# Switch stage rewritten around split operands, mixing in split operands, attention maxima over 61 rows

**Trace summary.** One profiled execution on the slowest core, in us unless ns is written; L12 is line 12 of the kernel. 1 busy time (PEld: TensorE's weight loads), 2 busy tenths in 40 slices (PEclk: granted clock), 3 DMA queues, 4 the chain that ended last, 5 costly groups with the idle time before them and its releaser, 6 DMA issues. The chain is left out here.

```text
span 4346.2 us, 86233 instructions
## 1 busy us (share of the span) xinstructions
PE 3810.0 (88%) x26704; PEld 2782.6 (64%) x26704; DVE 2802.8 (64%) x5184; ACT 1910.7 (44%) x3689; POOL 1420.1 (33%) x1788
## 2 busy tenths in 40 slices
PE   8959999999968888879989989998887875999998
PEld 5534444444436776669988877886665654777776
DVE  8968877777745444244434446665676764788887
ACT  4527777777845444354621114443332322333333
POOL 5522222222214333200000002221544543677776
PEclk9969999999979999989999989999999997999999
DMA  6874554445233222132337744444333331111111
GB/s 224 280 183 81 90 90 83 85 84 88 59 105 112 91 95 94 62 107 91 106 119 237 232 157 136 143 143 152 109 101 92 103 96 51 44 53 53 53 53 51
DMA packets 399197, 476.82 MB, mean 110 GB/s; under 512 B 91793, under 2 KB 302353, under 8 KB 397906
## 3 DMA queue, kind: packets, MB, share of 16 engines
q1 hardware_dynamic: 396754, 464.82, 38.0%
q0 software_dynamic: 2176, 8.39, 0.6%
HBM read 269.60 MB, written 201.88 MB: 108 GB/s over the span
## 5 line engine op out<-in xcount | busy, mean ns | idle before, releaser
L706 ACT ACTIVATE at_pt<-at_st 128x512 f32<-128x512 f32 x1152 | 625.3, 596 | 216.0 <-PE at_st L621 201.7
L743 DVE TENSOR_REDUCE at_parts<-at_sm 128x8 f32<-128x1024 f32 x320 | 390.3, 1220 | 151.4 <-PE at_sm L604 98.2
L573 POOL TENSOR_SCALAR_AFFINE_SELECT at_pt<-at_pt 128x256 f32<-128x256 f32 x512 | 198.9, 406 | 717.2 <-ACT at_pt L706 717.2
L621 PEld LDWEIGHTS at_st<-at_qs,at_ks 64*128 64x128 f32 x1536 | 134.9, 191 | 378.6 <-ACT at_pt L706 335.9
L621 PE MATMUL at_st<-at_qs,at_ks 64*128 64x512 f32 (+3 forms) x1536 | 294.1, 421 | 77.0 <-ACT at_pt L706 52.9
L741 DVE TENSOR_REDUCE at_parts<-at_sm 128x2 f32<-128x1024 f32 x256 | 312.4, 1220 | 32.3 <-PE at_sm L597 28.7
L638 PE MATMUL at_o<-at_pt,at_vs 128*32 128x512 f32 (+3 forms) x3072 | 326.8, 514 | 0.7 <-ACT at_nmt L695 0.4
L597 PE MATMUL at_sm<-at_ks,at_qs 48*128 48x128 f32 (+3 forms) x2304 | 274.6, 326 | 42.7 <-DMA at_ks<-s_qk_parts 28.0
L2169 DVE SCALAR_TENSOR_TENSOR rt_acc<-rt_p_r,rt_gt,rt_acc 128x256 f32<-128x256 f32 x512 | 246.9, 482 | 87.1 <-PE rt_p_r L2040 70.1
L597 PEld LDWEIGHTS at_sm<-at_ks,at_qs 48*128 48x128 f32 x2304 | 199.2, 201 | 88.9 <-DVE at_parts L743 43.2
L1974 POOL TENSOR_SCALAR_AFFINE_SELECT rt_asb<-rt_asb 128x512 f32<-128x512 f32 x256 | 153.3, 635 | 311.2 <-ACT rt_asb L2115 311.2
(11 more groups left out here) (235 smaller groups left out, 8359.9 us busy)
## 6 DMA issues: line engine op xcount, KB each, us to landing
s_qk_parts<-pr_part_t SPq DMA_DIRECT2D x64, 512.0 KB, 5.0
s_ec_t<-di_ect SPq DMA_DIRECT2D x64, 512.0 KB, 2.7
mx_ect<-s_ec_t SPq DMA_DIRECT2D x64, 512.0 KB, 3.6
at_qs<-s_qk_parts SPq DMA_DIRECT2D x192, 128.0 KB, 4.2
at_ks<-s_qk_parts SPq DMA_DIRECT2D x192, 128.0 KB, 6.8
s_o_t<-at_ot SPq DMA_DIRECT2D x64, 256.0 KB, 2.2
mx_ot<-s_o_t SPq DMA_DIRECT2D x64, 256.0 KB, 3.8
s_v<-pm_vp SPq DMA_DIRECT2D x64, 256.0 KB, 2.2
```

The lines of the kernel that those rows point to most:

```text
L621: mm = pe.matmul(st[(2 * n + par) % 3][:, at:at + w], ks[u][half(par, 64), r, j * P:j * P + P], qs[u][half(par, 64), r, q0:q0 + w], start= ...
L706: ac.activation(pt[n % NP][:, par], st[(2 * n + par) % 3][:, :], ACT.Exp, scale=DH ** -0.5) \
L743: ve.tensor_reduce(to[:, :, at:at + 3 * step_of + 1:step_of], sm[m % 2][:, :, :].rearrange("p a (x n) -> p a x n", n=P), AX.X, ALU.max).th ...
```

**Timings so far.**

| stretch of the span, us | PE busy | DVE busy | ACT busy | POOL busy | granted clock |
|---|---|---|---|---|---|
| 600 to 900, attention | 272.87 | 231.79 | 221.42 | 73.68 | 0.94 |
| 2288 to 2560, mixing | 272.00 | 132.75 | 39.28 | 5.30 | 1.00 |
| 3640 to 3720, start of the switch | 39.28 | 31.27 | 12.57 | 20.89 | 0.72 |
| 3720 to 4320, switch | 581.15 | 529.65 | 208.96 | 427.11 | 1.00 |

**Task.**

```python
# layer 0 attention: 16 heads of 16
scores = where(causal, -inf, einsum('bqhd,bkhd->bhqk', q, k) * scale); attn = softmax(scores)
# layer 0 soft mixture of experts, 8 experts x 128 slots
combine = softmax(logits.reshape(b, n, e * s), axis=-1)
out = einsum('bmd,bnm->bnd', eo, combine);  x = x + s * silu(out)
# layer 1 feed-forward, the switch: 16 blocks of 64 hidden units, one unit chosen in each block
lr = xf @ m1                                         # 256 -> 64
mask_logits = einsum('bl,lxy->bxy', lr, m2) + mb
quant_mask = argmax(mask_logits, axis=-1)            # the first of equal ones
mid = einsum('ai,aji->aj', xf, w1p[j, quant_mask]);  relu = jax.nn.relu(mid)
res = einsum('aj,aji->ai', relu, w2p[j, quant_mask]) + b2;  x = x + s * silu(res)
```

**Modification.** Attention: the three rows that hold a query's negated maximum stand at row 61 and above instead of 48, and the products for the maxima run over 61 rows of each half. Rows 48 to 60 are zero in the queries.

Mixing: both operands are split into a high part (ScalarE) and a low part (VectorE), and three fp32r products of 258 columns take the place of each fp32 product of 257. The stages behind get larger lags.

Switch: xn comes turned from memory, stored by an earlier stage. m1 stands twice side by side, so that the low rank product gives 128 rows; ScalarE rounds them and VectorE leaves the low parts in the lower 64, for logits of two fp32r products a half. Marks, ramp, candidates and pick are bf16. h is split from PSUM: ScalarE writes the high part, VectorE the low one. The gate product goes from VectorE to GpSimd. The constants are loaded and split separately. The order on VectorE is new.

```diff
@@ attention
-ROWS = 3 * DH
+NM_ROW = 61
-                        mm = pe.matmul(sm[m % 2][:, par, at:at + w], qs[u][half(par, ROWS), r, i * P:i * P + P],
-                                       ks[u][half(par, ROWS), r, k0:k0 + w], start=x == 0 or kind == "rest",
+                        mm = pe.matmul(sm[m % 2][:, par, at:at + w], qs[u][half(par, NM_ROW), r, i * P:i * P + P],
+                                       ks[u][half(par, NM_ROW), r, k0:k0 + w], start=x == 0 or kind == "rest",
@@ mixing
-                    mm = pe.matmul(pc[u][:, 0:D + 1], ect[:, i % 4, m], eos[:, bass.ds(first + m, 1)].rearrange("p a d -> p (a d)"),
-                                   start=m == 0, stop=m == E - 1)
+                    for n, (p, q) in enumerate(((0, 0), (0, 1), (1, 0))):
+                        mm = pe.matmul(pc[u][:, 0:D + 2], ecr[:, u, p, m],
+                                       eor[:, bass.ds(b % 2, 1), q, m].rearrange("p a d -> p (a d)"),
+                                       start=m == 0 and n == 0, stop=m == E - 1 and n == 2)
-            staggered(pe, ALL, [(3, project), (2, turn_back), (1, turn_and_mix)], TILES)
+            staggered(pe, ALL, [(8, project), (7, turn_back), (6, turn_and_mix)], TILES)
+            def ec_keep_hi(t, b, i):
+                u = i % 2
+                ac.wait_ge(*tile_in[i % 4](quarter(b, i) + 1))
+                ac.wait_ge(*mixed(t - 1))
+                ac.activation(ecr[:, u, 0], ect[:, i % 4], ACT.Copy).then_inc(ec_hi.sem, 1)
-            staggered(ac, ALL, [(2, copies)], TILES)
+            staggered(ac, ALL, [(0, eo_keep_hi), (5, ec_keep_hi), (7, copies)], TILES)
+            def ec_keep_lo(t, b, i):
+                u = i % 2
+                ve.wait_ge(*ec_hi(t + 1))
+                ve.tensor_tensor(ecr[:, u, 1], ect[:, i % 4], ecr[:, u, 0], ALU.subtract).then_inc(ec_lo.sem, 1)
-            staggered(ve, ALL, [(3, gate_step), (1, divide)], TILES)
+            staggered(ve, ALL, [(0, eo_keep_lo), (8, gate_step), (5, ec_keep_lo), (6, divide)], TILES)
@@ switch
-        top = ph.sb("top", [P, F])
-        cand = ph.sb("cand", [P, F])
-        mx2 = ph.sb("mx2", [P, BLK])
-        pick = ph.sb("pick", [P, F])
+        top = ph.sb("top", [P, F], BF16)
+        cand = ph.sb("cand", [P, F], BF16)
+        mx2 = ph.sb("mx2", [P, BLK], BF16)
+        pick = ph.sb("pick", [P, F], BF16)
@@ GpSimd
-            staggered(gp, ALL, [(5, scale), (2, rank_top), (1, rest_of_xn), (3, rest_of_h), (5, add_x)])
+            staggered(gp, ALL, [(5, scale), (2, rank_top), (1, rest_of_xn), (5, gate), (5, add_x)])
@@ TensorE
                 for n in range(0, F, 512):
-                    mm = pe.matmul(p_l[:, n:n + 512], lrT[:, u], m2s[:, n:n + 512], start=True, stop=True)
+                    pe.matmul(p_l[:, n:n + 512], lrr[:, u], m2r[:, n:n + 512], start=True, stop=False)
+                    mm = pe.matmul(p_l[:, n:n + 512], lrb[:, u], m2l[:, n:n + 512], start=False, stop=True)
-            staggered(pe, ALL, [(1, turn), (2, hidden), (1, low_rank), (4, result), (3, turn_hidden)])
+            staggered(pe, ALL, [(2, hidden), (1, low_rank), (4, result), (3, turn_hidden)])
@@ ScalarE
-                    ac.activation(hT[:, u, 4 * r:4 * r + 4], p_h[r][:, :, :], ACT.Copy).then_inc(h_copied.sem, 1)
-                ac.wait_ge(*h_copied(2 * t + 2))
-                ac.activation(hr[:, u, 0], hT[:, u], ACT.Copy).then_inc(h_hi.sem, 1)
+                    ac.activation(hr[:, u, 0, 4 * r:4 * r + 4], p_h[r][:, :, :], ACT.Copy).then_inc(h_hi.sem, 1)
@@ VectorE
+            def rest_of_low_rank(t, k, u):
+                ve.wait_ge(*lr_hi(t + 1))
+                ve.tensor_tensor(lrr[Y:2 * Y, u], p_x[Y:2 * Y, 0:P], lrr[Y:2 * Y, u], ALU.subtract).then_inc(lr_lo.sem, 1)
...
+            def rest_of_h(t, k, u):
+                for r in range(2):
+                    ve.wait_ge(*h_hi(2 * t + r + 1))
+                    ve.tensor_tensor(hr[:, u, 1, 4 * r:4 * r + 4], p_h[r][:, :, :], hr[:, u, 0, 4 * r:4 * r + 4],
+                                     ALU.subtract).then_inc(h_lo.sem, 1)
+
             def add_bias(t, k, u):
                 ve.wait_ge(*res_made(t + 1))
-                ve.wait_ge(*sf_done(t - 1))
+                ve.wait_ge(*sg_done(t - 1))
                 ve.tensor_tensor(f[:, u], p_r[:, 0:D], b2s[:, :], ALU.add).then_inc(f_done.sem, 1)
...
-            staggered(ve, ALL, [(2, tops), (5, gate), (2, pass_chosen), (4, add_bias)])
+            staggered(ve, ALL, [(2, tops), (1, rest_of_low_rank), (4, add_bias), (2, pass_chosen), (3, rest_of_h)])
```

More of the change, by code:

```diff
@@ L1331, in mix_and_gate @@
         wo = ph.sb("wo", [P, 2, D])
-        eos = ph.sb("eos", [P, 2 * E, D + 1])
+        eos = ph.sb("eos", [P, 2, E, D + 2])
+        eor = ph.sb("eor", [P, 2, 2, E, D + 2], F32R)
         ect = ph.sb("ect", [P, 4, E, P])
+        ecr = ph.sb("ecr", [P, 2, 2, E, P], F32R)
         ot = ph.sb("ot", [P, 4, G, P])
@@ L1351, in mix_and_gate @@
         passed = ph.sem("passed")
+        eo_hi = ph.event("eo_hi")
+        eo_lo = ph.event("eo_lo")
+        ec_hi = ph.event("ec_hi", credit=8)
+        ec_lo = ph.event("ec_lo", credit=8)
         sig = lambda name, unit=1: ph.event(name, unit, credit=8)
@@ L1396, in _ @@
         def _(gp):
-            gp.memset(eos[:, :, D:D + 1], 1.0).then_inc(ones_set, 1)
+            gp.memset(eos[:, :, :, D:D + 1], 1.0).then_inc(ones_set, 1)
+            gp.memset(eos[:, :, :, D + 1:D + 2], 0.0).then_inc(ones_set, 1)
             for v in range(2):
-                gp.dma_start(eos[:, v * E:v * E + E, 0:D], eo[v].rearrange("e p d -> p e d")).then_inc(eo_in.sem, 16)
+                gp.dma_start(eos[:, v, :, 0:D], eo[v].rearrange("e p d -> p e d")).then_inc(eo_in.sem, 16)
                 gp.wait_ge(*eo_in(v + 1))
@@ L1445, in project, with eo_keep_hi @@
                 mm.then_inc(projected.sem, 1)
-            staggered(pe, ALL, [(3, project), (2, turn_back), (1, turn_and_mix)], TILES)
+            staggered(pe, ALL, [(8, project), (7, turn_back), (6, turn_and_mix)], TILES)
         @block.scalar
         def _(ac):
+            ac.wait_ge(ones_set, 2)
+            def eo_keep_hi(t, b, i):
+                if i == 0:
+                    ac.wait_ge(*eo_in(b + 1))
+                    ac.wait_ge(*mixed(b * TILES - TILES))
+                    v = bass.ds(b % 2, 1)
+                    ac.activation(eor[:, v, 0].rearrange("p a e d -> p (a e) d"), eos[:, v].rearrange("p a e d -> p (a e) d"),
+                                  ACT.Copy).then_inc(eo_hi.sem, 1)
+            def ec_keep_hi(t, b, i):
[3 more added lines that the diff above has]
+                ac.activation(ecr[:, u, 0], ect[:, i % 4], ACT.Copy).then_inc(ec_hi.sem, 1)
             def copies(t, b, i):
@@ L1458, in copies, with eo_keep_lo @@
                 ac.activation(ont[:, u], pn[u][:, :, :], ACT.Copy).then_inc(on_copied.sem, 1)
-            staggered(ac, ALL, [(2, copies)], TILES)
+            staggered(ac, ALL, [(0, eo_keep_hi), (5, ec_keep_hi), (7, copies)], TILES)
         @block.vector
         def _(ve):
+            ve.wait_ge(ones_set, 2)
+            def eo_keep_lo(t, b, i):
+                if i == 0:
+                    v = bass.ds(b % 2, 1)
+                    ve.wait_ge(*eo_hi(b + 1))
+                    ve.tensor_tensor(eor[:, v, 1].rearrange("p a e d -> p (a e) d"), eos[:, v].rearrange("p a e d -> p (a e) d"),
+                                     eor[:, v, 0].rearrange("p a e d -> p (a e) d"), ALU.subtract).then_inc(eo_lo.sem, 1)
+            def ec_keep_lo(t, b, i):
+                u = i % 2
+                ve.wait_ge(*ec_hi(t + 1))
+                ve.tensor_tensor(ecr[:, u, 1], ect[:, i % 4], ecr[:, u, 0], ALU.subtract).then_inc(ec_lo.sem, 1)
             def divide(t, b, i):
@@ L1518, in project_memory @@
         xr = ph.sb("xr", [P, 2, D])
-        xT = ph.sb("xT", [P, 2, 4, P])
+        xT = ph.sb("xT", [P, 4, 4, P])
         mt = ph.sb("mt", [P, 2, 2, 2])
@@ L1580, in project_memory @@
         xn_stored = [sig(f"xn_stored{u}", 16) for u in range(4)]
+        xT_stored = [sig(f"xT_stored{u}", 16) for u in range(4)]
         stored = [sig(f"stored{u}", 16 * 4) for u in range(4)]
@@ L1602, in store_xn, with store_turned @@
                 sp.dma_start(xn_d[t], xn[:, i % 4]).then_inc(xn_stored[i % 4].sem, 16)
+            def store_turned(t, k, i):
+                sp.wait_ge(*turn_copied(t + 1))
+                sp.dma_start(xn_t[t], xT[:, i % 4, 0:2]).then_inc(xT_stored[i % 4].sem, 16)
             def store(t, k, i):
@@ L1723, in turn @@
                 ac.wait_ge(*turned(t + 1))
-                ac.wait_ge(*sc_done(t - 1))
-                ac.activation(xT[:, u], p_t[:, :, :], ACT.Copy).then_inc(turn_copied.sem, 1)
+                ac.wait_ge(*sc_done(t - 3))
+                ac.wait_ge(*xT_stored[i % 4](quarter(k, i)))
+                ac.activation(xT[:, i % 4], p_t[:, :, :], ACT.Copy).then_inc(turn_copied.sem, 1)
                 ac.wait_ge(*g_made(t - 1))
@@ L1787, in project @@
```

(135 more changed lines are left out.)

40 lines of the change are left out of this document (15 added, 25 removed).

**Forecast.** In the switch, a loop through TensorE and VectorE was to set the tile at about 11.0 us. The sum 4354 + 77 + 15 - 32 - 22 - 5 = 4387 us gave a forecast of 4385 us, range 4335 to 4425.

**Outcome.** The edit cost 1.8% of the run time.

The changed kernel took 4434.47 us (median of 4, 4428.27 to 4439.73) against 4353.86 us (median of 4, 4352.31 to 4357.16): ratio 1.0184, 95% interval 1.0166 to 1.0201. Faster was ruled out, and the forecast of 4385 us (4335 to 4425) had the side right and was 49 us too low.

The account below looks back on a forecast made before the run.

Parts of the forecast that it names:

- the term for TensorE's clock: Switch: waiting of 2.4 us a tile may lower TensorE's clock, adding 15 us to the kernel.
- The ring: Switch: TensorE's products and VectorE's bias-to-h work wait on each other, about 11.0 us a tile against 9.8, costing 77 us.
- bf16, the way in which it might have ended faster: Switch: bf16 maximum and pick take half the time, loop 9.8 us a tile, kernel 4300 us; faster 0.24.
- Mixing with split operands: Mixing: twenty-four products of 130 ns replace sixteen passes of 228 ns, saving 0.53 us a tile, 32 us in all.
- the loss at each batch: Mixing: a small loss at each batch, given no separate size, within the 32 us saving.
- The start of the switch: Start of the switch: TensorE no longer waits 32 us for GpSimd's weight split, saving about 22 us.
- Maxima over 61 rows: Attention maxima: 61 rows with the same columns save 0 to 10 us through the clock, taken as 5 us.

**Why the direction was right and the size was not.**

The main cause, stated outright: the rewrite moved the bias addition in front of the pick in VectorE's order. As VectorE runs in order, h of a tile then had to wait for the result product made in the same round, and TensorE's hidden products wait for h, so that work of both engines that had overlapped stood in one ring. With the bias addition put back behind the pick and nothing else, the changed kernel fell from 4434 to 4311.56 us, below the 4352 us of the kernel before; with that one exchange made in the kernel before, it rose from 4352 to 4470.44 us. The forecast had this mechanism and the side right; the size failed at the term for TensorE's clock, 15 us in the forecast and 73 us as measured.

**The ring.** Read from the trace of before as 3.0 + 0.6 + 3.1 us on TensorE and 4.2 us on VectorE with handovers, it was forecast as 11.0 us a tile against 9.8 us. With TensorE kept at full clock, by products that nothing reads put into its wait, it measured 10.92 us, which is (10.92 - 9.78) x 64 = 73 us where 77 us was forecast. The mechanism was right, but so near a match is in part luck. In that run the pick took 1479 ns on the mean and not 1226 ns, held up by GpSimd in half of the tiles, which is 16 us that the forecast did not have; without them the ring is 10.67 us a tile and 57 us in all. It is shorter than forecast because the result products begin 3.27 us behind the hidden ones (4000.41 and 4003.68 us), where the rows of before have 3.56 us (4001.60 and 4005.16 us). In the kernel before with only the order changed, the ring is 11.58 us less 0.62 us of lengthened hidden products, 10.96 us, as forecast.

**TensorE's clock, the term that was mis-sized.** The forecast added 15 us for it. Filling TensorE's wait with products that nothing reads brought the kernel from 4434 to 4370.22 us, 64 us less, and the granted clock in the switch from 0.90 to 1.00. The products on the ring became 73 us shorter (hidden from 261.5 to 196.4 us of busy time, low rank from 47.2 to 39.4 us), and the pick, held up more often in that run, took back 9 us of it. So the clock cost 73 us in the changed kernel. The waits for h are 2.7 us on the mean (169.3 us over 63 tiles) in an 11.9 us tile, and in some tiles the products after one run at the lower of the two levels (1.2 instead of 2.4 GHz): twelve hidden products take 3.07 us in one tile and 4.26 us in the next. What the forecast missed is where these slow products fall. They come right behind the wait, and those are links of the ring, so what each slow stretch adds to them makes the tile longer and leaves the wait in place. The 15 us was a round figure and was not worked out from rows; the granted clock of 0.94 in the attention stage showed that TensorE loses clock where it waits, but gave no price for a place on the ring. The Trainium skill says in "TensorE: Matmul & The Clock Gate", section "What's actually happening", that the default state is throttled and activity releases the throttle. The run with the filled wait agrees: more products, clock 1.00, 64 us less.

**bf16, the way in which it might have ended faster.** It was said that a maximum and a pick in bf16 might take half the time and bring 4300 us. They did not: the second maximum took 1209 ns (1206 ns in fp32), the pick 1226 ns in the run with the bias put back (1229 ns in fp32). In the changed kernel its mean was even 1344 ns, another 8 us on the ring, for a reason told in the last section. The Trainium skill, "VectorE: DVE Perf Modes", section "The perf-mode tier table", gives `tensor_reduce` one rate for all types, which agrees with 1209 ns, and `tensor_tensor` a double rate in bf16, which the pick does not show. The Trainium skill, "Vector Engine (DVE) Microarchitecture Reference", section "5.1 Performance modes — why throughput varies by op and dtype", reports a two-source operation with 2-byte operands at the single rate where one element is read 16 times; the pick reads each block maximum 64 times, and 1226 ns agrees.

**What was given back elsewhere.** Mixing with split operands: twenty-four products in 3.14 us against sixteen passes in 3.65 us; the stage's products shortened by 26.4 us, forecast 32 us. From 2288 to 2540 us TensorE stood 7.7 us there, at six waits for the attention output that VectorE divides, where it stood for nothing before. VectorE splits a batch's expert outputs ahead of each of them, so this is the loss at each batch that the forecast called small. The start of the switch: 13.6 us, forecast 22 us; TensorE no longer waits for the weight split, but it then stands 20.7 us until xn is in, whose load is issued behind the ten loads of constants. Maxima over 61 rows: 0.4 us, forecast 5 us; the same columns in the same 274.6 us. Retrieval, whose code is the same, came 3.2 us shorter, no more than it differs between runs (604.8 us in the changed kernel, 597.8 us with the bias put back). Together 44 us, where 59 us was forecast.

The sum as measured: 4354 + 57 (ring) + 8 (the pick held up) + 73 (clock) - 26 - 14 - 4 = 4448 us, where 4434 us was measured. Of the 14 us between, 4 us is the end of the switch, which came sooner (from the last h to the end of the span 18.5 us in place of 22.4 us), and 8 us is the difference between the two profiled executions, 88.5 us apart, and the medians, 80.6 us apart. The few that are left are not resolved: with identical code ahead of the switch two executions reached it 12 us apart.

**What the other parts of the rewrite are worth.** With the bias put back, a tile takes 10.10 us, still above the 9.78 us of before, though TensorE is busy 8.6 us in it (476.37 of 560 us) in place of 9.5 us (542.55 of 560 us). There the maximum and marks, GpSimd's ranking (2.14 us), the second maximum, pick, h, bias and the low parts of h form VectorE's own round. Taking the gate product off VectorE did not shorten it: before, that product stood in the time of the ranking, and without it VectorE stands in the same place, 94 us before the second maximum in place of 7.5 us. The low parts of h, 81.8 us, came on top. So the relief of TensorE in the switch bought nothing even with the right order. That kernel is 40 us faster than the one before for other reasons. In its profiled execution the first h comes 54 us sooner: 42 us as in the changed kernel, from mixing and the start of the switch in the main, and 12 us in the stages ahead, which may be chance. Against that stand 20 us lost on 63 tiles of the switch.

**What to carry to other kernels.**

Before a function is moved in an engine's list, follow what it waits for: on an engine that runs in order, all that stands behind it inherits its wait, and one that waits for another engine's last work of the round, put in front of what that engine needs next, makes a ring of both. Add up the ring, not the engines' busy times: here VectorE was busy 8.0 us and TensorE 9.2 us of an 11.9 us tile. Where the ring leaves TensorE waiting, price the clock by the products that come right behind the wait. At half rate in every tile the hidden products alone would have taken as long again, 196 us more as an estimate; 65 us was measured, as only some of them were slow. Nearer came one minus the granted clock, times the length of the stage, an estimate: 0.11 x 750 = 83 us where the ring's products were 73 us longer, and in the kernel before with the order changed 0.06 x 729 = 44 us where they were 40 us longer. A filled wait is a cheap way to measure it.

**What the runs showed of the hardware that was not expected.**

VectorE and GpSimd operations that read two tensors from SBUF held each other up, and the one that began second took the longer. In the kernel before, the gate product took 2.42 to 2.54 us in 61 tiles, each begun 0.13 to 0.25 us behind the ranking multiply on GpSimd. In the last three tiles no ranking was left to run beside it, and it took 0.42 to 0.43 us. In that kernel with the bias moved forward the gate product mostly began 0.02 to 0.20 us ahead of the multiply; its mean was 459 ns in place of 2344 ns, and the multiply's 2543 ns in place of 2384 ns. In the changed kernel the pick took 1.73 to 1.76 us in the 15 tiles where GpSimd's 0.7 us multiply had begun 0.05 to 0.08 us before it, and 1.22 to 1.23 us where the multiply was over or began later. With the bias put back behind the pick, GpSimd's last addition began 0.26 us behind the pick and took 1.55 us in place of 0.74, and with the wait filled its multiply took 1.72 us the same way.

It means that the 150 us of the gate product in the profile before were mostly waiting: at 0.43 us a tile it is only 28 us of work. The busy time of an operation that runs beside such a one on the other engine is not what its removal gives back.
